# Relus moved from ScalarE to VectorE, the ring cut from 16 to 12 groups with two tiles by single rows in every round, and the target lists loaded behind x

## The chip, the cores and the metric

The kernel runs on one core of a Trainium2 chip. Times are device microseconds (us) of one execution. Five engines run at once, each with its own instruction queue: TensorE (PE, matmuls), VectorE (DVE), ScalarE (ACT), GpSimd (POOL) and SyncE (SP, which only issues transfers). They are ordered by semaphores alone.

## The reference

A graph network of three layers on 12,500 nodes of 128 features and 212,500 edges, sorted by their target node. Normalisation, relu and an encoder come first:

```python
h = x @ enc_w + enc_b
for l in range(3):
    e = edge_attr @ edge_w[l] + edge_b[l]          # 212,500 x 128
    msg = relu(h_list[l][src] + e)
    agg = segment_sum(msg, dst, num_segments=n_nodes)
    z = (1.0 + eps[l]) * h_list[l] + agg
    z = relu(z @ mlp_w1[l] + mlp_b1[l]) @ mlp_w2[l] + mlp_b2[l]
    h_list.append(relu(z))
out = x + concatenate(h_list, axis=1) @ out_w + out_b
```

## The kernel before

Edges are cut into tiles of 128 and tiles into groups of 4: 1661 tiles, 416 groups (the last has one tile). A group's source rows `h[src]` (128 edges x 128 floats a tile) are fetched from a table in HBM into a slot of the ring `rows`, which has 16 slots (`RING`), so 16 groups make a round and a layer has 26 rounds, 25 of them in a loop.

Fetching a tile goes in one of two ways. GpSimd issues one indirect gather for the whole tile (L410); the addresses are made by GpSimd itself. Two tiles of each round go by rows instead: the last tile of groups 13 and 14 (`SHARED_GROUP`, `SYNC_GROUP`). For these SyncE and ScalarE load addresses from the table `row_at` into registers, 16 or 8 at a time (L344, L592), and issue one 512-byte transfer for each row (L347, L595). SyncE takes all 128 rows of group 14 and 48 of group 13, ScalarE the other 80 of group 13, 8 after each of ten relus. A slot may be filled again when TensorE has summed the group that was in it (`agg_done`); GpSimd and SyncE both wait for that.

For each group k TensorE makes the edge terms of group k + 2 in PSUM (`e_terms`, L690), VectorE makes the mask of targets (`one_hot`, L937), adds the terms to the rows (`add_terms`, L951), ScalarE takes the relu of the rows (L605), and TensorE multiplies rows with mask (`window_sums`, L694), which VectorE adds into the aggregate `agg_t` (L947). Nodes are done 512 at a time (a unit), at most one unit in a half-round of 8 groups, as soon as no later edge can reach them: `node_z`, `node_h`, `node_out` on TensorE, their relus on ScalarE (`relu_z` L547, `relu_h` L556), then `node_take` on VectorE (L988 to L994) and the store of the new rows from ScalarE's queue. A layer starts when the last unit of the layer before is stored. The edge attributes come in half-rounds into two buffers `attr`, loaded from ScalarE's queue.

Ahead of the layers, x is loaded in parts on ScalarE's queue, normalised (statistics on VectorE, L811), turned and multiplied by the encoder; copies of the result (L834 on VectorE, L479 on ScalarE) are stored as the first table from SyncE's queue, which also carries the target lists `dst_n` and `dst_i` and the indices `idx`. VectorE finds each group's lowest and highest target (`find_spans`, L838, L839), and from these the tables of bases, units and addresses (`find_units`, ending with L884). SyncE's row transfers and the edge loops wait for these tables.

## Time and profile before

| | |
|---|---|
| time, median of 3 runs | 6133.55 us (6132.04 to 6134.28) |
| the profiled execution's own time | 6146.68 us |
| its span, first to last instruction | 6144.7 us |
| mean granted TensorE clock | 0.58 of full speed |

The page's busy share counts an engine's own instructions. Instructions that only issue a transfer, load a register or wait are not in it: SyncE has none other, so it stands in no list of busy engines and is read from the timeline of its queue. In a row of the timeline the first number is the start in us from the span's start, the second the duration; a bracket is the idle time of the engine just before, and what ended it.

### The profile page before, as it was taken

To read this page: it belongs to the slowest core of one execution; us is meant where nothing else is said; L and a number is where in the kernel's file an instruction comes from. 1 tells how busy PE (TensorE), PEld (TensorE's weight loads), DVE (VectorE), ACT (ScalarE), POOL (GpSimd) and SP (SyncE) were. 2 spreads that over 40 slices of the span, in tenths; PEclk is the share of its full clock that TensorE was granted. 3 is DMA by queue.
4 is the path that set the end of the run, shared out by engine and by line. 5 is a ranking of instruction groups with operands and counts; after the bars stand their busy time and mean duration, and the time that the engine had idled before them with its cause. 6 is when DMAs were issued, how large, how long until landed. Compare 5 with 4: busy or idle time off the path is not lost.

```text
span 6144.7 us, 99522 instructions
## 1 busy us (share of the span) xinstructions
PE 4787.3 (78%) x14396; PEld 2978.2 (48%) x14397; DVE 1650.7 (27%) x4169; ACT 991.8 (16%) x1597; POOL 4607.5 (75%) x4920
## 2 busy tenths in 40 slices
PE   7877777777877777777777777777777777777777
PEld 5544444444444444444444444444444444444444
DVE  6222222222222222222222222222222222222222
ACT  5111111111111111111111111111111111111111
POOL 7777777777777677777777777767777777777776
PEclk8566555555555555555555555555555555555555
DMA  4222222222222222222222222222222222222222
GB/s 143 65 65 66 63 65 65 65 65 65 65 65 63 64 63 65 65 64 64 65 65 65 63 65 65 65 62 63 65 65 65 63 65 65 65 65 64 65 65 60
DMA packets 226384, 408.03 MB, mean 66 GB/s; under 512 B 102513, under 2 KB 125301, under 8 KB 225317
## 3 DMA queue, kind: packets, MB, share of 16 engines
q0 software_dynamic: 154464, 316.65, 18.8%
q10 hardware_dynamic: 38176, 70.63, 3.8%
q1 hardware_dynamic: 33293, 16.92, 1.0%
q14 instruction: 435, 3.56, 0.2%
q8 instruction: 16, 0.26, 0.0%
HBM read 378.11 MB, written 25.69 MB: 66 GB/s over the span
## 4 chain that ended last, share of the span: by engine, by line
POOL 34%; PE 18%; issue 16%; SPq 13%; DMA 10%; DVE 4%; ACT 3%; ACTq 1%; POOLq 0%; DVEq 0%
POOL rows L410 34%; PE bank L694 11%; SPq L347 10%; DMA rows<-h_table,idx 10%; PE bank L690 6%; SPq L344 3%; DVE rows L951 3%; ACT rows L605 3%; ACTq L595 1%; PE bank L713 0%; PE bank L668 0%; PE bank L715 0%; PE bank L660 0%; DMA h_table<-rows 0%; DVE onehot L811 0%
## 5 line engine op out<-in xcount | busy, mean ns | idle before, releaser
L410 POOL DMA_INDIRECT rows<-h_table,idx x4827 | 4570.2, 947 | 1508.8 <-issue 1327.7
L694 PEld LDWEIGHTS bank<-onehot,rows 128*128 128x128 f32 x9966 | 2070.0, 304 | 2728.3 <-ACT rows L605 2617.9
L694 PE MATMUL bank<-onehot,rows 128*128 128x64 f32 x9966 | 2216.5, 397 | 1310.8 <-ACT rows L605 1306.1
L690 PE MATMUL bank<-edgew,attr 65*128 65x512 f32 x2496 | 2217.9, 1001 | 9.1 <-DMA w2s<-w 9.1
L951 DVE TENSOR_TENSOR rows<-bank,rows 128x512 f32<-128x512 f32 x1248 | 861.0, 690 | 3536.1 <-DMA rows<-h_table,idx 3193.7
L605 ACT ACTIVATE rows<-rows 128x512 f32<-128x512 f32 x1248 | 783.6, 628 | 5068.1 <-DVE rows L951 4838.6
L690 PEld LDWEIGHTS bank<-edgew,attr 65*128 65x128 f32 x2496 | 658.5, 307 | 268.8 <-issue 268.8
L937 DVE TENSOR_TENSOR onehot<-bank,dst_rel 128x256 f32<-128x256 f32 x1248 | 518.7, 416 | 204.4 <-issue 204.4
L947 DVE TENSOR_TENSOR agg_t<-bank,agg_t 128x64 f32 x1248 | 271.8, 218 | 648.0 <-PE bank L694 644.6
L734 PE MATMUL bank<-outw,h_t 128*128 128x128 f32 x588 | 150.2, 399 | 0.7 <-ACT h_t L556 0.7
L713 PE MATMUL bank<-agg_t,w1s 128*128 (+1 forms) x150 | 149.1, 1097 | 1.5 <-DVE agg_t L947 1.5
L721 PE MATMUL bank<-hid,w2s 128*128 128x512 f32 x300 | 145.6, 609 | 0.0
L734 PEld LDWEIGHTS bank<-outw,h_t 128*128 128x128 f32 x588 | 142.7, 327 | 1.4 <-ACT h_t L556 1.4
L715 PE MATMUL bank<-agg_t,w1s 128*128 (+1 forms) x150 | 125.1, 932 | 0.0
L547 ACT ACTIVATE hid<-bank,b1s 128x512 f32<-128x512 f32 (+1 forms) x150 | 94.3, 668 | 18.3 <-PE bank L713 9.7
L715 PEld LDWEIGHTS bank<-agg_t,w1s 128*128 128x128 f32 x150 | 50.3, 335 | 74.9 <-issue 74.4
L721 PEld LDWEIGHTS bank<-hid,w2s 128*128 128x128 f32 x300 | 52.3, 196 | 37.1 <-issue 34.4
L994 DVE TENSOR_TENSOR out_acc<-bank,out_acc 128x512 f32 (+1 forms) x75 | 50.5, 674 | 17.6 <-PE bank L734 17.6
L556 ACT ACTIVATE h_t<-bank,b2s 128x512 f32<-128x512 f32 (+1 forms) x75 | 49.9, 666 | 21.4 <-PE bank L721 21.1
L988 DVE COPY h_n<-bank 128x512 f32<-128x512 f32 (+1 forms) x50 | 33.7, 674 | 55.4 <-PE bank L731 52.1
L405 POOL TENSOR_SCALAR rows<-out_acc,rstd,nmr 128x128 f32<-128x128 f32 x75 | 32.6, 454 | 14.5 <-DVE nmr L827 14.5
L668 PEld LDWEIGHTS bank<-outw,hid 128*128 128x128 f32 x200 | 28.6, 209 | 28.2 <-issue 21.0
(85 smaller groups left out, 459.9 us busy)
## 6 DMA issues: line engine op xcount, KB each, us to landing
rows<-h_table SPq DMA_DIRECT2D x13728, 0.5 KB
rows<-h_table ACTq DMA_DIRECT2D x6240, 0.5 KB
rows<-h_table,idx POOLq DMA_INDIRECT x4827, 2.5
attr<-ea_t ACTq DMA_DIRECT2D x155, 256.0 KB
h_table<-h_n ACTq DMA_DIRECT2D x48, 256.0 KB
h_table<-rows SPq DMA_DIRECT2D x24, 256.0 KB, 2.7
out<-out_acc ACTq DMA_DIRECT2D x24, 256.0 KB, 2.2
out_acc<-x_t ACTq DMA_DIRECT2D x4, 1280.0 KB, 11.3
```

The costliest lines, as they stand in the source:

```text
L344: sp.load(at, row_at[u:u + 1, bass.ds(b * EP + first, CHUNK)])
L347: sp.dma_start(row.bitcast(u8), table_row(l, sp, at[i])).then_inc(fetched, 16)
L410: return g.indirect_dma_start(dst, None, h_table[l % 2], bass.IndirectOffsetOnAxis(ap=index, axis=0))
L605: nc.scalar.activation(part, part, ACT.Relu).then_inc(relued, 1)
L690: return nc.tensor.matmul(dst[0:EP, 0:tiles * D], cols, edgew[:, l, 0:tiles * D], start=True, stop=True)
L694: last = nc.tensor.matmul(dst[:, 0:WIN], rows[0:EP, slot, j, :], onehot[0:EP, hot_slot, j, :], start=(j == 0), stop=(j == tiles - 1))
L715: nc.tensor.matmul(zt_ps[:, 0:cols], w1s[:, D:2 * D], moving, start=True, stop=True).then_inc(z_done, 1)
L721: last = nc.tensor.matmul(zh_ps[:, 0:cols], w2s[:, c, :], hid[:, c, 0:cols], start=(c == 0), stop=(c == HC - 1))
L734: last = nc.tensor.matmul(zh_ps[:, j * D:(j + 1) * D], cols[:, j, :], outw[:, l + 1, :], start=True, stop=True)
L937: return v.tensor_tensor(onehot[0:EP, slot, 0:tiles, :], numbers[0:EP, :].unsqueeze(1).broadcast_to([EP, tiles, WIN]), dst_rel[0:EP, bass. ...
L947: return v.tensor_tensor(cols, ps[:, 0:WIN], cols, ALU.add)
L951: return v.tensor_tensor(part, ps[0:EP, 0:tiles * D].rearrange("p (t d) -> p t d", d=D), part, ALU.add)
```

## The change

The relus of the edges (now L1036) and of the node units (L969 to L982) run on VectorE. The add of edge terms and rows writes its result in PSUM (L1034), and the relu reads it there and writes the ring; it waits for the add by a semaphore. ScalarE has no arithmetic left in the layers: it issues rows, the attributes and the stores.

The ring has 12 slots; a round has two halves of 6 groups, and a layer has 34 rounds in full and one of 8 groups. The last tiles of groups 5 and 11 go by rows, in the last round those of groups 5 and 6. SyncE issues 68 rows of each, ScalarE 60, in chunks of up to 32. A layer has 1591 gathers instead of 1609, and 8960 rows instead of 6656 (4760 on SyncE and 4200 on ScalarE, before 4576 and 2080). The padded lists grow from 416 groups to 420 and from 52 half-rounds to 70.

The lists `dst_n`, `dst_i` and `idx` go behind x on ScalarE's queue; the two reductions of `find_spans` stand behind the copies 18 and 20 (`find_end`), and both attribute buffers are loaded ahead.

```diff
@@ -9,8 +9,10 @@
 WIN = 64
 TG = 4
 EP = P
-HB = 8
-RING = 16
+HALVES = ((0, 6), (6, 6))
+HB = 6
+RING = 12
+SLOTS = 16
 UT = 4
 UC = UT * P
...
 NHOT = 4
-SYNC_GROUP, SHARED_GROUP = 14, 13
-SHARED_BY_SYNC = 48
-CHUNK = 16
-ACT_ROWS = 8
+ROW_GROUPS = (5, 11)
+LAST_ROW_GROUPS = (5, 6)
+BY_SYNC = 68
+CHUNKS = {"sync": (24, 24, 20), "act": (32, 28)}
 S0 = 32
 N0 = 4
 
...
@@ -261,6 +262,12 @@
             return nc.s_assert_within(unit - 1, 0, ND - 1, skip_runtime_bounds_check_because=(
                 "the table holds 1 to ND or 0, and 0 is branched around"))
 
+        def row_groups(body):
+            return LAST_ROW_GROUPS if isinstance(body, int) and body == NFULL else ROW_GROUPS
...
             byte = eng.snap(at, donate=True, min_val=0, max_val=(NR * P - 1) * (D * 4))
             return h_bytes[l % 2][bass.ds(byte, D * 4)].rearrange("(a d) -> a d", a=1)
+
+        def fetch_rows(eng, l, b, u, first, chunks, named):
+            for count in chunks:
+                with ExitStack() as held:
+                    at = [held.enter_context(eng.register(f"row_at{next(named)}")) for _ in range(count)]
+                    eng.load(at, row_at[u:u + 1, bass.ds(b * EP + first, count)])
+                    for i in range(count):
+                        row = rows[first + i:first + i + 1, row_groups(b)[u], TG - 1, :]
+                        eng.dma_start(row.bitcast(u8), table_row(l, eng, at[i])).then_inc(fetched_of(b, u), 16)
+                first += count
 
         @block.sync
         def _(sp):
...
                 else:
                     sp.dma_start(h_last[0], made[:, 0:LAST * D]).then_inc(p_stored[i % 4], 16)
-                if i == 8:
-                    sp.dma_start(dst_n, dst_g.rearrange("c (g e) -> c g e", g=GR)).then_inc(s_dst, 16)
-                if i == 10:
-                    sp.dma_start(dst_i, dst_t).then_inc(s_dst_t, 16)
                 if i == 12:
-                    sp.dma_start(idx[0:EP, :], src_t).then_inc(idx_in, 16)
-                    for u, k in enumerate((SYNC_GROUP, SHARED_GROUP)):
+                    for u, k in enumerate(ROW_GROUPS):
                         of_group = src_g.rearrange("(b t) e -> b t e", t=RING * TG)[:, k * TG + TG - 1, :]
-                        sp.dma_start(row_at[u:u + 1, :].rearrange("a (b e) -> a b e", e=EP), of_group.unsqueeze(0))\
-                          .then_inc(row_at_in, 16)
+                        full = row_at[u:u + 1, 0:NFULL * EP].rearrange("a (b e) -> a b e", e=EP)
+                        sp.dma_start(full, of_group[0:NFULL, :].unsqueeze(0)).then_inc(row_at_in, 16)
+                        tile = (NFULL * RING + LAST_ROW_GROUPS[u]) * TG + TG - 1
+                        sp.dma_start(row_at[u:u + 1, NFULL * EP:], src_g[tile:tile + 1, :]).then_inc(row_at_in, 16)
                 if i == 14:
                     sp.dma_start(encb[:, :], enc_b).then_inc(s_par, 16)
...
-                    sp.dma_start(attr[0][0:KA - 1, :], ea_t[:, 0:HB * EP]).then_inc(attr_in[0], 16)
+                    for half, (start, n) in enumerate(HALVES):
+                        sp.dma_start(attr[half][0:KA - 1, 0:n * EP], ea_t[:, start * EP:(start + n) * EP])\
+                          .then_inc(attr_in[half], 16)
                 if 0 <= i - (NI - TG - 2) < TG:
                     j = i - (NI - TG - 2)
                     cols = slice(j * D, (j + 1) * D)
...
-                    freed(SHARED_GROUP)
-                    fetch_rows(b, 1, SHARED_GROUP, SHARED_BY_SYNC, shared_fetched)
-                    freed(SYNC_GROUP)
-                    fetch_rows(b, 0, SYNC_GROUP, EP, sync_fetched)
+                    for u, group in enumerate(row_groups(b)):
+                        freed(group)
+                        fetch_rows(sp, l, b, u, 0, CHUNKS["sync"], named)
 
                 if l == 0:
                     for u in range(4):
...
             for part in range(NPARTS):
                 load_x(act, part)
                 if part == 1:
                     act.dma_start(encw[:, :], enc_w).then_inc(s_enc, 16)
+            act.dma_start(dst_n, dst_g.rearrange("c (g e) -> c g e", g=GR)).then_inc(s_dst, 16)
+            act.dma_start(dst_i, dst_t).then_inc(s_dst_t, 16)
+            act.dma_start(idx[0:EP, :], src_t).then_inc(idx_in, 16)
             act.wait_ge(s_const, N_CONST)
             nc.scalar.activation(first_root[:, :], lneps[:, :], ACT.Sqrt, bias=lneps[:, 0:1])
 
...
+                def load_attr(first, half, n):
+                    act.dma_start(attr[half][0:KA - 1, 0:n * EP], ea_t[:, bass.ds(first * EP, n * EP)])\
+                       .then_inc(attr_in[half], 16)
+
+                def store_unit(b, half):
+                    unit = load_unit(act, b * 2 + half)
+                    with act.If(unit > 0):
+                        (store if l < L - 1 else store_out)(unit_before(unit))
 
                 act.wait_ge(stored, l * NU * 16 + 16)
-                with act.Fori(0, NFULL) as b:
-                    edge_body(b, RING)
-                edge_body(NFULL, REST)
+                for u in range(2):
+                    fetch_rows(act, l, 0, u, BY_SYNC, CHUNKS["act"], named)
+                with act.Fori(0, NFULL - 1) as c:
+                    for half, (start, n) in enumerate(HALVES):
+                        wait_apart(act, e_done, c * RING + (l * NG + start + n + S0))
+                        load_attr((c + 1) * RING + start, half, n)
+                        store_unit(c, half)
+                        wait_apart(act, agg_done, c * RING + (l * NG + ROW_GROUPS[half] + 1 + S0))
+                        fetch_rows(act, l, c + 1, half, BY_SYNC, CHUNKS["act"], named)
+                for half, (start, n) in enumerate(HALVES):
+                    act.wait_ge(e_done, (NFULL - 1) * RING + l * NG + start + n + S0)
+                    load_attr(NFULL * RING + start, half, min(n, REST - start))
+                    store_unit(NFULL - 1, half)
+                    act.wait_ge(agg_done, (NFULL - 1) * RING + l * NG + LAST_ROW_GROUPS[half] + 1 + S0)
+                    fetch_rows(act, l, NFULL, half, BY_SYNC, CHUNKS["act"], named)
...
@@ -833,10 +812,11 @@
                     dve.wait_ge(p_stored[i % 4], i // 4 * 16)
                 v.tensor_copy(p_rows[i % 4], h_ps[i % 2][:, :].rearrange("p (t d) -> p t d", d=D)).then_inc(p_copied_v, 1)
 
+            def find_end(u, op):
+                dve.wait_ge(s_dst, 16)
+                own(v.tensor_reduce(lo[:, u, :], dst_n, AX.X, op))
+
             def find_spans():
-                dve.wait_ge(s_dst, 16)
-                own(v.tensor_reduce(lo[:, 0, :], dst_n, AX.X, ALU.min))
-                own(v.tensor_reduce(lo[:, 1, :], dst_n, AX.X, ALU.max))
                 own(v.tensor_tensor(span[:, :], lo[:, 1, :], lo[:, 0, :], ALU.subtract))
                 own(v.tensor_copy(spans_i[:, 0, :], lo[:, 0, :]))
                 v.tensor_copy(spans_i[:, 1, :], span[:, :]).then_inc(s_span, 1)
...
                     scale_and_shift(part)
+                if i == 18:
+                    find_end(0, ALU.min)
+                elif i == 20:
+                    find_end(1, ALU.max)
...
+                def relu_z(i, cols=UC):
+                    n = l * NU + i
+                    for c, ps in enumerate((zh_ps, zt_ps)):
+                        dve.wait_ge(z_done, n * HC + (c + 1 + N0))
+                        v.tensor_scalar(hid[:, c, 0:cols], ps[:, 0:cols], b1s[:, l * HC + c:l * HC + c + 1], 0.0,
+                                        ALU.add, ALU.max).then_inc(hid_ready, 1)
+
+                def relu_h(i, cols=UC):
+                    n = l * NU + i
+                    dve.wait_ge(h_done, n + (1 + N0))
+                    dve.wait_ge(o_done, n + N0)
+                    dve.wait_ge(seeded, (L - 1) * NU + N0 if l == L - 1 else n + N0)
+                    v.tensor_scalar(h_t[:, 0:cols], zh_ps[:, 0:cols], b2s[:, l:l + 1], 0.0, ALU.add, ALU.max)\
+                     .then_inc(h_ready, 1)
...
-                        add_terms(k, e_ps[k % NE_PS], tiles).then_inc(summed, 1)
-                        if kk == 4 and groups - half * HB >= HB:
+                        per_full = TG - (k in ROW_GROUPS)
+                        per_last = (TG - (k in LAST_ROW_GROUPS)) * (k < REST)
+                        here = TG - (k in row_groups(b))
+                        dve.wait_ge(gathered[k], (b * per_full + (l * (NFULL * per_full + per_last) + here)) * 16)
+                        part = rows[0:EP, k, 0:tiles, :]
+                        total = e_ps[k % NE_PS][0:EP, 0:tiles * D].rearrange("p (t d) -> p t d", d=D)
+                        v.tensor_tensor(total, total, part, ALU.add).then_inc(summed, 1)
+                        dve.wait_ge(summed, first_group + (k + 1 + S0))
+                        v.tensor_scalar(part, total, 0.0, None, ALU.max).then_inc(relued, 1)
+                        if kk in (2, 3, 4) and in_full:
                             with dve.If(unit > 0):
-                                node_take(unit_before(unit))
+                                (relu_z, relu_h, node_take)[kk - 2](unit_before(unit))
                     for k in range(max(groups - 2, 0), groups):
```

How the order of instructions changes, at the three places that the prediction speaks of. The rows are those of the built program, by line, operation and names (out<-in) with the shape; ISA is a register or semaphore instruction.

SyncE's loop over rounds before, from the last chunk of group 13 to the first of group 14: each chunk is a load of addresses and 16 row transfers, and there are 3 chunks of group 13 and 8 of group 14 in a round.

```order
L344 ISA
L344 TENSOR_LOAD row_at
L347 DMA rows<-h_table 1x512 x16
L230 REGISTER_ALU
L344 ISA
L344 TENSOR_LOAD row_at
L347 DMA rows<-h_table 1x512 x16
```

The loop in the changed kernel from its start, a whole half-round: three chunks, then the wait for the next slot.

```order
L379 ISA
L307 ISA
L307 TENSOR_LOAD row_at
L310 DMA rows<-h_table 1x512 x24
L307 ISA
L307 TENSOR_LOAD row_at
L310 DMA rows<-h_table 1x512 x24
L307 ISA
L307 TENSOR_LOAD row_at
L310 DMA rows<-h_table 1x512 x20
L231 REGISTER_ALU
```

A chunk has grown from 16 rows to 24, 24 and 20, a round has 6 chunks and 136 rows instead of 11 and 176.

VectorE in the loop's body, groups 1 and 2 of a round, before (`[waits ...]` names the semaphores that an instruction waits for):

```order
L937 TENSOR_TENSOR onehot<-bank,dst_rel 128x256
L951 TENSOR_TENSOR rows<-bank,rows 128x512 [waits gathered1,e_done]
L937 TENSOR_TENSOR onehot<-bank,dst_rel 128x256
L947 ISA [waits added,agg_done]
L947 TENSOR_TENSOR agg_t<-bank,agg_t 128x64
L951 TENSOR_TENSOR rows<-bank,rows 128x512 [waits gathered2,e_done]
```

The same two groups in the changed kernel, with the unit's first relus behind group 2:

```order
L923 TENSOR_TENSOR onehot<-bank,dst_rel 128x256
L1034 TENSOR_TENSOR bank<-bank,rows 128x512 [waits gathered1,e_done]
L1036 TENSOR_SCALAR rows<-bank 128x512 [waits summed]
L923 TENSOR_TENSOR onehot<-bank,dst_rel 128x256
L933 ISA [waits added,agg_done]
L933 TENSOR_TENSOR agg_t<-bank,agg_t 128x64
L1034 TENSOR_TENSOR bank<-bank,rows 128x512 [waits gathered2,e_done]
L1036 TENSOR_SCALAR rows<-bank 128x512 [waits summed]
L1038 COMPARE_AND_BRANCH
L972 ISA
L973 TENSOR_SCALAR hid<-bank,b1s 128x512 [waits z_done]
```

The add's result now stands in PSUM (`bank`), and the relu of the group comes directly behind it in the same queue.

SyncE's queue ahead of the layers, before: the lists stand between the stores of the first table.

```order
L298 DMA h_table<-rows 128x512 x9
L302 DMA rows<-dst_g 104x2048
L298 DMA h_table<-rows 128x512 x2
L304 DMA rows<-dst_t 128x1664
L298 DMA h_table<-rows 128x512 x2
L306 DMA idx<-src_t 128x1664
L309 DMA row_at<-src_g 1x26x128 x2
```

ScalarE's queue at its start in the changed kernel:

```order
L296 DMA out_acc<-x_t 128x1024
L296 DMA out_acc<-x_t 128x1536
L459 DMA encw<-enc_w 128x128
L296 DMA out_acc<-x_t 128x2560 x4
L460 DMA rows<-dst_g 105x2048
L461 DMA rows<-dst_t 128x1680
L462 DMA idx<-src_t 128x1680
```

The three lists have left the queue of the stores and stand behind the last part of x, ahead of ScalarE's first arithmetic.

## Rows read from the trace of the kernel before

**Rows 1.** The page's first part: busy us (share of the span) and instructions of each engine

```profile
PE 4787.3 (78%) x14396; PEld 2978.2 (48%) x14397; DVE 1650.7 (27%) x4169; ACT 991.8 (16%) x1597; POOL 4607.5 (75%) x4920
```

**Rows 2.** Stretches, L410 alone: bounds, length, GpSimd busy (count), TensorE clock, DMA share, GB/s

```profile
2100.00:4090.00 1990.00, 1504.39 (x1591) 0.58 0.23 65
4130.00:6120.00 1990.00, 1504.37 (x1591) 0.56 0.23 65
```

**Rows 3.** The chain of waits where the three layers end: start, us, what

```profile
2074.31 2.68 DMA rows<-h_table,idx
2077.02 0.70 DVE rows L951
...
2090.07 0.95 POOL rows L410
...
4105.49 0.70 DVE rows L951
...
4118.52 0.95 POOL rows L410
...
6131.95 0.70 DVE rows L951
```

**Rows 4.** SyncE: its lines (ns min/median/max; first, last start) and timeline stretches

```profile
L347 SPq DMA_DIRECT2D rows<-h_table x13728: 224/225/460, 91.7 to 6125.8; - x199
...
L344 SPq TENSOR_LOAD <-row_at x858: 978/1142/1589, 90.4 to 6119.3; - x172
...
2863.11 5.07 SPq L347 DMA_DIRECT2D rows<-h_table  x16
...
2863.11 11.56 SPq L347 DMA_DIRECT2D rows<-h_table  x32
...
400.05 600.03 SPq L347 DMA_DIRECT2D rows<-h_table  x1400
```

**Rows 5.** What SyncE's queue waited for: us in total, times, longest us

```profile
SPq L231 <- PE bank L694: 133.7, 55, 14.4
SPq L365 <- DVEq L885: 32.1, 1, 32.1
```

**Rows 6.** VectorE's register loads of one value and of eight: ns min/median/max

```profile
L258 DVEq TENSOR_LOAD <-unit_at x156: 306/316/354, 122.1 to 6099.8; - x156
...
L1011 DVEq TENSOR_LOAD <-base_row x156: 592/601/615, 122.8 to 6100.4; - x156
```

**Rows 7.** ScalarE: a chunk of 8 rows in the timeline, and its address loads

```profile
2957.25 2.79 ACTq L595 DMA_DIRECT2D rows<-h_table  x8
...
L592 ACTq TENSOR_LOAD <-row_at x780: 542/722/1279, 124.9 to 6110.2; - x195
```

**Rows 8.** Groups of VectorE instructions by line: busy us, mean ns | idle before

```profile
L951 DVE TENSOR_TENSOR rows<-bank,rows 128x512 f32<-128x512 f32 x1248 | 861.0, 690 | 3536.1 <-DMA rows<-h_table,idx 3193.7 <-DMA rows<-h_table 219.6 <-PE bank L690 121.5
...
L988 DVE COPY h_n<-bank 128x512 f32<-128x512 f32 (+1 forms) x50 | 33.7, 674 | 55.4 <-PE bank L731 52.1 <-issue 3.2
```

**Rows 9.** Timeline ahead of the layers: a list on SyncE's queue, VectorE's copies and reductions

```profile
29.93 0.45 SPq L302 DMA_DIRECT2D rows<-dst_g  x1
...
38.24 0.69 DVE L834 COPY rows<-bank 128x512 f32<-128x512 f32 x1 [2.59 <-DMA h_table<-rows]
...
44.87 0.69 DVE L834 COPY rows<-bank 128x512 f32<-128x512 f32 x1 [1.08 <-DMA h_table<-rows]
...
50.36 0.69 DVE L834 COPY rows<-bank 128x512 f32<-128x512 f32 x1 [3.04 <-PE bank L653]
...
55.91 2.28 DVE L838 TENSOR_REDUCE lo<-rows 104x4 f32<-104x2048 int32 x1
58.22 2.29 DVE L839 TENSOR_REDUCE lo<-rows 104x4 f32<-104x2048 int32 x1
```

**Rows 10.** Timeline of VectorE's tables, and one gather of GpSimd beside them

```profile
78.96 1.45 DVE L859 TENSOR_TENSOR rows<-later_lo,ends 1x1248 f32<-1x1248 f32 x1
...
88.37 1.88 DVE L884 TENSOR_SCALAR row_at<-row_at 2x3328 int32<-2x3328 int32 x1
...
86.53 3.84 POOL L410 DMA_INDIRECT rows<-h_table,idx  x1 [0.30 <-issue]
```

More of the change, by code:

```diff
@@ L47, in gnn_kernel @@
     NGP = NTE // TG
-    NB = NGP // HB
-    NBU = NG // HB
+    NB = NGP // RING * 2
+    NBU = NFULL * 2 + sum(REST >= start + n for start, n in HALVES)
     L = w1.shape[0]
@@ L338, in far_pass @@
                         sp.dma_start(far_attr[0:KA - 1, :], ea_t[:, bass.ds(g * EP, EP)]).then_inc(f_attr, 16)
-                def fetch_rows(b, u, group, count, fetched):
-                    for first in range(0, count, CHUNK):
-                        with ExitStack() as held:
-                            at = [held.enter_context(sp.register(f"sync_at{next(named)}")) for _ in range(CHUNK)]
-                            sp.load(at, row_at[u:u + 1, bass.ds(b * EP + first, CHUNK)])
-                            for i in range(CHUNK):
-                                row = rows[first + i:first + i + 1, group, TG - 1, :]
-                                sp.dma_start(row.bitcast(u8), table_row(l, sp, at[i])).then_inc(fetched, 16)
                 def fetch_body(b):
@@ L430, in _ @@
                         g.wait_ge(idx_in, 16)
-                    if l == 0 and group == HB:
+                    if l == 0 and group == 8:
                         g.wait_ge(s_ready, 1)
@@ L435, in _ @@
                     tiles = min(TG, NTR - group * TG)
-                    if slot in (SYNC_GROUP, SHARED_GROUP):
+                    if slot in row_groups(group // RING):
                         tiles = TG - 1
@@ L589, in fetch_rows @@
-                def fetch_rows(b, first):
-                    with ExitStack() as held:
-                        at = [held.enter_context(act.register(f"act_at{next(named)}")) for _ in range(ACT_ROWS)]
-                        act.load(at, row_at[1:2, bass.ds(b * EP + first, ACT_ROWS)])
-                        for i in range(ACT_ROWS):
-                            row = rows[first + i:first + i + 1, SHARED_GROUP, TG - 1, :]
-                            act.dma_start(row.bitcast(u8), table_row(l, act, at[i])).then_inc(shared_fetched, 16)
@@ L597, in edge_body @@
-                def edge_body(b, groups):
-                    for k in range(groups):
-                        half, kk = k // HB, k % HB
-                        if kk == 0 and groups - k >= HB:
-                            unit = load_unit(act, b * 2 + half)
-                        tiles = real_tiles(b, k)
-                        act.wait_ge(summed, b * RING + (l * NG + k + 1 + S0))
-                        part = rows[0:EP, k, 0:tiles, :]
-                        nc.scalar.activation(part, part, ACT.Relu).then_inc(relued, 1)
-                        if kk == 1:
-                            load_next_attr(b, half)
-                        if kk in (2, 3, 5) and groups - half * HB >= HB:
-                            with act.If(unit > 0):
-                                (relu_z if kk == 2 else relu_h if kk == 3 else
-                                 store if l < L - 1 else store_out)(unit_before(unit))
-                        if k == 0 and not (isinstance(b, int) and b == 0 and l == 0):
-                            wait_apart(act, agg_done, b * RING + (l * NG + SHARED_GROUP + 1 + S0 - RING))
-                        if k < (EP - SHARED_BY_SYNC) // ACT_ROWS:
-                            fetch_rows(b, SHARED_BY_SYNC + k * ACT_ROWS)
@@ new lines, in _ @@
+                for half, (start, n) in enumerate(HALVES):
[4 more added lines that the diff above has]
+                    fetch_rows(act, l, NFULL, half, BY_SYNC, CHUNKS["act"], named)
+                for half, (start, n) in enumerate(HALVES):
+                    if REST >= start + n:
+                        store_unit(NFULL, half)
+                    if l < L - 1:
+                        act.wait_ge(e_done, NFULL * RING + l * NG + min(start + n, REST) + S0)
+                        load_attr(start, half, n)
@@ L761, in edge_body @@
                     for k in range(groups):
-                        half, kk = k // HB, k % HB
-                        if kk == 0 and groups - k >= HB:
+                        half, kk = in_half(k)
+                        in_full = groups >= sum(HALVES[half])
+                        if kk == 0 and in_full:
                             unit = load_unit(pe, b * 2 + half)
@@ L851, in find_units @@
                 cur = 0
-                own(v.tensor_reduce(later_lo[cur][:, 0:NB], base_row[:, :].rearrange("a (b g) -> a b g", g=HB), AX.X,
-                                    ALU.min))
+                in_rounds = base_row[:, :].rearrange("a (b r) -> a b r", r=RING)
+                low = later_lo[cur][:, 0:NB].rearrange("a (b h) -> a b h", h=2)
+                for half, (start, n) in enumerate(HALVES):
+                    own(v.tensor_reduce(low[:, :, half], in_rounds[:, :, start:start + n], AX.X, ALU.min))
                 reach = 1
```

83 lines of the change are left out of this document (31 added, 52 removed).

## The prediction

> **What bounds the kernel now.** I read the page's list of busy engines first. TensorE shows 78%, GpSimd 75%, VectorE 27% [rows 1]; two engines near three quarters say little by themselves, so the next view is GpSimd's gathers stretch by stretch. In 1990 us of layer 1 there stand 1591 of them, 1.251 us each with no hole, the same in layer 2 [rows 2]. A round of the ring is 62 gathers, 77.6 us. The reader is to see a metronome: GpSimd never waits for a slot, so the busy share under-reads it (the time between two gathers is its own). The chain of waits at the layers' ends confirms it: the last full group's gather lands 2.68 us after its issue, VectorE adds it at 2077.0 (4105.5, 6132.0 in the later layers), and some 13 us later the next layer's first gather starts, at 2090.1 and 4118.5 [rows 3]. From first gather to last add, layer 1 takes 2015.4 us and layer 2 2013.4.
>
> The second reading is SyncE's queue, which is in no list of busy engines. It issues 176 single rows a round. A chunk of 16 rows spans 5.07 us; two chunks span 11.56, so a chunk comes every 6.49 [rows 4]. Within a chunk a row costs (5.07 - 0.225) / 15 = 0.323 us; the rest is the load of 16 addresses, 1.142 us [rows 4]. In layer 0 SyncE starts at 91.7, 32 us after GpSimd, because it waits 32.1 us for VectorE's tables [rows 4, 5]; it runs behind and issues 1400 rows in 600 us, 75.4 us a round [rows 4]. Eleven chunks make 71.4 of these; 4.0 are the loop's branch, two waits and small stalls. So SyncE alone needs 75.4 of GpSimd's 77.6: its waits for free slots add up to only 133.7 us over the run [rows 5]. It is nearly as tight as GpSimd.
>
> **Gathers.** Two tiles of 48 by rows instead of two of 64: a layer keeps 34 x 46 + 27 = 1591 gathers instead of 1609. 18 x 1.251 = 22.5 us less for GpSimd in each layer. From first gather to the landing of the last full group it would then need 1589 x 1.251 + 2.7 = 1990.5 us.
>
> **SyncE's rows.** 136 a round in chunks of 24, 24, 20, twice. An address more in a load costs (601 - 316) / 7 = 41 ns by VectorE's loads of one and of eight values [rows 6]. Chunk of 24: 6.49 + 8 x (0.323 + 0.041) = 9.40; of 20: 6.49 + 4 x 0.364 = 7.95. Six chunks: 53.5 us. The remainder of 4.0 stays whole (57.5 a round) or shrinks with the rows to 3.1 (56.6); I take 3.6, since the branch stays and the stalls shrink: 57.1. GpSimd's round is 46 x 1.251 = 57.5. The two are now level, and what decides is the layer's end. The last round has only 8 groups, and its tiles by rows, 5 and 6, stand next to the end. From SyncE's first row to its last are 34 x 57.1 + 52.3 = 1994 us (the last round without its branch, wait and first load). Its rows have no landing time in these views; I take the gather's 2.7, for a smaller transfer (below it nothing, above it a microsecond or so). So the last full group is complete 1996.7 us after SyncE's first row, 6 us after GpSimd's own.
>
> **Layers 1 and 2.** SyncE begins with the gathers, a load of eight more addresses later: 0.3. Layer 1: 2015.4 becomes 1997.0, -18.4; layer 2: 2013.4 becomes 1997.0, -16.4.
>
> **Layer 0.** SyncE starts when the tables are ready. Two things come earlier. The two reductions of the targets, 2.28 + 2.29 us, leave the stretch after the copies; they go behind copies 18 and 20, into gaps where VectorE waits for TensorE (3.04 us before the copy at 50.36); if they overfill the second gap, a few tenths come back. And its copies no longer wait 2.59 and 1.08 us for stores that stood behind the target lists on SyncE's queue, which starts them at 29.93 [rows 9]; the lists now go behind x on ScalarE's. Together 8.2 us. Against it, the tables grow: the addresses from 3328 to 4480 elements, 1.88 to 2.5 us [rows 10]; the comparison from 1248 to 1680, 1.45 to 1.9 [rows 10], its sum alike, and two doubling steps more: 2.1 in all. Ready 6.1 us earlier, first row 0.3 for the larger load: 91.7 becomes 85.9. Plus 1996.7: the last group is complete at 2082.6, against 2077.0. Layer 0 gets slower by 5.6 us, although GpSimd has fewer gathers in it: SyncE's late start, which a slack of 2 us a round paid back before, stays to the end.
>
> **The relus.** Nearest row for PSUM to SBUF on VectorE: a copy of the same size, 674 ns; ScalarE had a like time, and the add keeps its 690 [rows 8]. 1248 x 0.674 + 225 x 0.674 = 993 us more on VectorE, 1651 becomes 2644, 43%. What hides it: a group lasts 4.8 us and VectorE has under half of it. The relu now waits for its own add; behind it in the queue stand the next mask and the addition into the aggregate, and TensorE waits for those no earlier than before. Cover gone, it would be 0.7 us a group, 290 a layer. At a layer's end the chain is the same length (add, relu, sums, node steps): 0.
>
> **ScalarE.** 60 rows a half-round: at 2.79 us for 8, 20.9; its load of 8 addresses is 0.722 [rows 7], so of 32 and 28 some 3.2 together; with attributes, a store and waits 27 at most, of 28.8. Covered, by little. In round 0 its rows start only after its own encoder work and come a few us late, while VectorE, after the same encoder work, is itself behind the gathers.
>
> **Sum.** +5.6 - 18.4 - 16.4 = -29 us on the profiled 6146.7 (span 6144.7 and 2 around it), 13 above the median of 6133.55. I carry the difference over: 6104.
>
> **A page on queues.** SyncE's row takes 0.323 us of issue [rows 4]; for 512 bytes that is what sets the pace. The Trainium skill, DMA: Bandwidth & Descriptors, section Issuing engines are not separate DMA queues, says that issuing from several engines saves only sequencer time, usually small beside the transfer; by that SyncE would bound nothing and the first rival below would be the result. The traced 75.4 us a round in layer 0, without a wait, speaks against it here.
>
> **Rivals.**
> *GpSimd stays the bound.* SyncE at its 56.6: layers 1 and 2 end with GpSimd (-24.9, -22.9), layer 0 at 85.9 + 34 x 56.6 + 52.3 + 2.7 = 2065 (-12): -59, 6074. For it: stalls that scale; against: the branch doesn't. 0.17.
> *It does nothing.* SyncE at 57.4: 10 us a layer more than forecast, -29 + 30 = 0: 6134. For it: the 4.0 kept nearly whole. 0.13.
> *Slower: SyncE's rows cost more beside a ScalarE that issues twice as densely.* Place: lines of single rows, every round. 9 ns a row is 1.2 us a round, 42 a layer, +126: about 6230. It decides from 0.28 us a round, 2 ns a row. For it: 120 of ScalarE's rows in 57 us instead of 80 in 78. Against: SyncE's 75.4 a round have ScalarE's chunks of 2.79 us in them already [rows 4, 7]. 0.15.
> *VectorE's relus hold up GpSimd.* While VectorE ran its SBUF-only steps, the tables at 86.4 to 90.3, one gather took 3.84 us instead of 0.95 [rows 10]. At 0.67 us of standstill for each of 1248 relus: +840, near 6940. Against: copies and adds with an operand in PSUM run all through the 1591 evenly spaced gathers [rows 2, 8], and the new add writes PSUM so that the relu reads it there. 0.04.
> The Trainium skill says the same in GPSIMD Engine Reference, section 1 Specifications: the interfaces are shared, with contention for VectorE steps in a 2-port mode or with two SBUF inputs.
>
> **How the numbers follow.** Forecast 0.51, its own range 6083 to 6125 (0.2 us a round either way). The range over all runs from the first rival's 6074 to the high bound, 57.5 a round: 0.4 x 34 = 14 a layer, +41, 6145; with a microsecond for the landing, 6073 to 6146. It leaves out the two slower cases. Within 0.2% (12 us, about what a measurement can tell) lie the second rival and the forecast's upper edge: 0.18. Faster 0.62, slower 0.20.
>
> **What would show it.** Gathers still 1.251 apart: relus harmless. SyncE near 57.1 a round with almost no wait for slots in any layer; VectorE's last full group released by a row, not by a gather, in all layers; layer 0 the only one that gains nothing; first row near 86. Wrong if SyncE waits for slots in layers 1 and 2 (then it is faster), or if its round exceeds 57.4.

## The result, and the profile after

The changed kernel takes 6239.28 us (6236.83 to 6242.41, 8 runs) where the kernel before takes 6133.57 in the same comparison: ratio 1.0173, interval 1.0162 to 1.0184. The forecast was 6104, its range 6073 to 6146. It is 106 us slower, outside the range and on the other side.

The page of the changed kernel: busy time by engine, the instruction queue's traffic, and the chain that ended last, by engine and by line.

```profile
PE 4713.7 (75%) x14396; PEld 3085.2 (49%) x14397; DVE 2680.3 (43%) x5645; ACT 77.3 (1%) x124; POOL 4546.5 (73%) x4866
...
q14 instruction: 572, 4.68, 0.2%
...
SPq 46%; POOL 24%; issue 22%; PE 4%; DMA 3%; DVE 1%; ACTq 0%; ACT 0%; DVEq 0%
SPq L310 36%; POOL rows L420 24%; SPq L307 10%; DMA rows<-h_table,idx 2%; PE bank L672 1%; PE bank L668 1%; PE bank L646 0%; DVE bank L1034 0%; DVE rows L1036 0%; DMA rows<-h_table 0%; PE bank L638 0%; ACTq L310 0%; DMA h_table<-rows 0%; PE bank L691 0%; PE bank L699 0%
```

VectorE stands at the 43% that was forecast. The chain, however, runs for almost half its length through SyncE's queue. The same stretches of GpSimd as in [rows 2], with the columns named there:

```profile
63.00:2053.00 1990.00, 1467.01 (x1550) 0.57 0.25 64
2190.00:4180.00 1990.00, 1499.37 (x1589) 0.57 0.26 65
4240.00:6230.00 1990.00, 1501.19 (x1591) 0.56 0.26 65
```

In layers 1 and 2 GpSimd does a whole layer's gathers in 1990 us, as forecast: the relus don't disturb it. Only in layer 0 it stands still. What follows the gathers is read from the chain at the layers' ends, which answers to [rows 3]:

```profile
2173.36 1.20 DMA rows<-h_table
2174.64 0.71 DVE bank L1034
...
2186.67 0.94 POOL rows L420
...
4231.45 0.71 DVE bank L1034
...
4243.15 0.94 POOL rows L420
...
6229.16 4.76 DMA rows<-h_table
...
6234.01 0.71 DVE bank L1034
```

Each layer's last full group is released by a row of SyncE's, as forecast, but at 2174.6 instead of 2082.6, and then 2056.8 us later instead of 2010.1 (1997.0 and 13.1 from the add to the next layer), and then 2002.6 instead of 2010.1. Against the forecast's own course the layers are off by +92.0, +46.8 and -7.5 us: 131 in all, the whole miss in the profiled execution (6248.5 against 6146.7 - 29 = 6117.7). Layer 2's time came near the forecast; what differs between three layers with the same code is the question.

SyncE's timeline gives each layer's pace, as the last line of [rows 4] did (start, length, rows issued):

```profile
599.88 600.25 SPq L310 DMA_DIRECT2D rows<-h_table  x1368
...
2799.95 600.25 SPq L310 DMA_DIRECT2D rows<-h_table  x1393
...
4300.02 360.03 SPq L310 DMA_DIRECT2D rows<-h_table  x890
```

With 136 rows a round that is 59.7 us in layer 0, 58.6 in layer 1 and, in a stretch of layer 2 that is almost free of waits, 55.0. The forecast was 57.1. The rows themselves go at one pace: from a round's first row to its last, 52.9, 52.9 and 52.6 us in the three layers. So the difference lies between rounds. One line's instructions in three short stretches, one from each layer (duration in ns min/median/max, first and last start): the loop's branch, the first instruction of the next pass, and for layer 0 what follows it.

```profile
L379 SPq COMPARE_BRANCH  x1: 45/45/45, 804.4 to 804.4; - x1
L379 SPq FUSED_REGOPS  x1: 50/50/50, 806.9 to 806.9; - x1
...
L307 SPq FUSED_REGOPS  x1: 52/52/52, 807.1 to 807.1; - x1
L307 SPq TENSOR_LOAD <-row_at x1: 1592/1592/1592, 809.1 to 809.1; - x1
...
L379 SPq COMPARE_BRANCH  x1: 45/45/45, 3236.2 to 3236.2; - x1
L379 SPq FUSED_REGOPS  x1: 50/50/50, 3239.5 to 3239.5; - x1
...
L379 SPq COMPARE_BRANCH  x1: 45/45/45, 5597.3 to 5597.3; - x1
L379 SPq FUSED_REGOPS  x1: 50/50/50, 5597.5 to 5597.5; - x1
```

Nothing is waited for at these places, and yet the return costs 2.5 us in layer 0, and 2.0 more three instructions later, ahead of the load; 3.3 in layer 1 (3.1 in its median pass); 0.2 in layer 2. Going through a pass instruction by instruction shows where it comes from. A pass is 290 instructions, and inside it there are small stalls exactly 128 instructions apart: behind the 3rd, 131st and 259th instruction in layer 0, the 33rd, 161st and 289th in layer 1, the 63rd and 191st in layer 2. They measure 0.34 us in layers 0 and 1 and 0.13 in layer 2. These marks cut the code into blocks of 128 instructions; the loop touches four blocks in layers 0 and 1 and three in layer 2. The instruction queue's transfers (packets, MB, share) in 600 us of each layer (from 500, 2600 and 5000 us on) say the same:

```profile
q14 instruction: 107, 0.88, 0.5%
...
q14 instruction: 55, 0.45, 0.2%
...
q14 instruction: 4, 0.03, 0.0%
```

A packet is 0.88 MB / 107 = 8.2 KB, 64 bytes for each of 128 instructions. Where a loop stands in four blocks, its code is fetched anew in every pass: layer 1's 55 packets in some 10 passes are five a pass. In layer 0 there are twice as many packets as in layer 1 because ScalarE's loop of 276 instructions has four blocks there too, and returns in 2.4 us; in layers 1 and 2 it has three and returns in 0.2. The kernel before shows the mark as well: its loop of 380 instructions touches four blocks in every layer and returns in 2.45 us.

The prologue missed too. GpSimd's first gather comes at 62.97 instead of 59.26, SyncE's first row at 91.6, where 85.9 was forecast. The transfers up to 62 us (GB/s in 40 slices, then KB and us from issue to landing), the third copies of ScalarE and of VectorE, and the first gather:

```profile
GB/s 0 180 396 431 416 423 429 423 423 423 428 395 252 295 353 397 422 399 279 186 180 169 169 112 223 23 334 19 174 171 171 144 55 253 346 254 288 202 186 261
...
rows<-dst_g ACTq DMA_DIRECT2D x1, 840.0 KB, 20.6
...
idx<-src_t ACTq DMA_DIRECT2D x1, 840.0 KB, 24.4
```

```profile
25.46 0.58 ACT L490 COPY rows<-bank 128x512 f32<-128x512 f32 x1 [2.36 <-DMA h_table<-rows]
...
31.18 0.69 DVE L813 COPY rows<-bank 128x512 f32<-128x512 f32 x1 [5.04 <-PE bank L631]
...
62.97 1.14 POOL L420 DMA_INDIRECT rows<-h_table,idx  x1 [7.76 <-DMA h_table<-rows]
```

The lists land only 20 to 24 us after their issue: they share the transfer engines, which then move some 420 GB/s, with the last of x and with the first stores of the table. ScalarE's third copy waits 2.4 us for such a store and comes at 25.5 (21.9 before). TensorE's next products wait for the work behind it on ScalarE, and VectorE's third copy waits 5.0 us for TensorE: it comes at 31.2, where it came at 26.0 before.

### The profile page after: what moved, and what is told of

Its sections match the earlier page's. It is cut to its first block, busy times and chain, and to the rows that moved or that the text cites. A ratio compares the mean times of both kernels' runs of the same rounds, so it can differ in the third digit from the quotient of the medians.

```text
span 6246.7 us, 113095 instructions
## 1 busy us (share of the span) xinstructions
PE 4713.7 (75%) x14396; PEld 3085.2 (49%) x14397; DVE 2680.3 (43%) x5645; ACT 77.3 (1%) x124; POOL 4546.5 (73%) x4866
## 4 chain that ended last, share of the span: by engine, by line
SPq 46%; POOL 24%; issue 22%; PE 4%; DMA 3%; DVE 1%; ACTq 0%; ACT 0%; DVEq 0%
SPq L310 36%; POOL rows L420 24%; SPq L307 10%; DMA rows<-h_table,idx 2%; PE bank L672 1%; PE bank L668 1%; PE bank L646 0%; DVE bank L1034 0%; DVE rows L1036 0%; DMA rows<-h_table 0%; PE bank L638 0%; ACTq L310 0%; DMA h_table<-rows 0%; PE bank L691 0%; PE bank L699 0%
## 5 line engine op out<-in xcount | busy, mean ns | idle before, releaser
L420 POOL DMA_INDIRECT rows<-h_table,idx x4773 | 4509.8, 945 | 1664.7 <-issue 1418.0
L672 PEld LDWEIGHTS bank<-onehot,rows 128*128 128x128 f32 x9966 | 2150.5, 308 | 2617.3 <-DVE rows L1036 2099.5
L672 PE MATMUL bank<-onehot,rows 128*128 128x64 f32 x9966 | 2168.5, 394 | 1433.6 <-DVE rows L1036 1427.6
L668 PE MATMUL bank<-edgew,attr 65*128 65x512 f32 x2496 | 2268.7, 1027 | 63.4 <-DMA attr<-ea_t 53.7
L1034 DVE TENSOR_TENSOR bank<-bank,rows 128x512 f32<-128x512 f32 x1248 | 868.7, 696 | 2183.8 <-DMA rows<-h_table,idx 1107.0
L1036 DVE TENSOR_SCALAR rows<-bank 128x512 f32<-128x512 f32 x1248 | 861.8, 691 | 42.8
L668 PEld LDWEIGHTS bank<-edgew,attr 65*128 65x128 f32 x2496 | 682.0, 315 | 377.0 <-issue 377.0
L973 DVE TENSOR_SCALAR hid<-bank,b1s 128x512 f32<-128x512 f32 (+1 forms) x150 | 109.2, 738 | 200.3 <-PE bank L691 161.7
L693 PEld LDWEIGHTS bank<-agg_t,w1s 128*128 128x128 f32 x150 | 50.3, 335 | 74.9 <-issue 74.4
L981 DVE TENSOR_SCALAR h_t<-bank,b2s 128x512 f32<-128x512 f32 (+1 forms) x75 | 55.3, 737 | 62.2 <-PE bank L699 62.2
L691 PEld LDWEIGHTS bank<-agg_t,w1s 128*128 128x128 f32 x150 | 40.8, 332 | 2.0 <-issue 2.0
```

The source lines that it names most:

```text
L420: return g.indirect_dma_start(dst, None, h_table[l % 2], bass.IndirectOffsetOnAxis(ap=index, axis=0))
L668: return nc.tensor.matmul(dst[0:EP, 0:tiles * D], cols, edgew[:, l, 0:tiles * D], start=True, stop=True)
L672: last = nc.tensor.matmul(dst[:, 0:WIN], rows[0:EP, slot, j, :], onehot[0:EP, hot_slot, j, :], start=(j == 0), stop=(j == tiles - 1))
L691: nc.tensor.matmul(zh_ps[:, 0:cols], w1s[:, 0:D], moving, start=True, stop=True).then_inc(z_done, 1)
L1034: v.tensor_tensor(total, total, part, ALU.add).then_inc(summed, 1)
L1036: v.tensor_scalar(part, total, 0.0, None, ALU.max).then_inc(relued, 1)
```

## The experiments

Theory of place: a loop whose code stands in three blocks of 128 instructions returns in 0.2 us, one that touches a fourth pays a fetch in every pass, and where the loop stands is set by how many instructions lie ahead of it on its queue. Rivals: the return is slow because of what else moves in a layer, or because another queue frees its slot late.

**SyncE's loops moved by 80 instructions.** The code of the three layers stands one behind the other on the queue, so what is put ahead of layer 0 moves all three loops.

```diff
                         fetch_rows(sp, l, b, u, 0, CHUNKS["sync"], named)
 
+                for _ in range(80 if l == 0 else 0):
+                    sp.sem_inc(padded, 1)
                 if l == 0:
                     for u in range(4):
                         sp.wait_ge(p_stored[u], (NI + 3 - u) // 4 * 16)
```

> 80 instructions that only raise an unused semaphore stand ahead of SyncE's layer 0; nothing else differs from the changed kernel. Theory of place: SyncE's loop of 290 instructions returns slowly (2.5 us, and 2.1 us more three instructions later in layer 0; 3.1 + 0.3 us in layer 1; 0.2 us in layer 2) because the stalls inside it, 128 instructions apart, mark blocks of code, and in layers 0 and 1 it touches four of them, in layer 2 three. The 80 instructions move the first mark in the loop from 3, 33 and 63 to 51, 81 and 111, so that all three loops touch three blocks: return 0.2 us in all layers, SyncE's round near 55 us in layers 0 and 1, GpSimd the bound again with 57.5 us a round. From the first gather of a layer to the first of the next 1990.5 + 13 = 2003.5 us instead of 2123.7 and 2056.5: 6239 - 173 = 6066 us. Rival, traffic: the return is slow because of what else moves in layers 0 and 1; instructions that do nothing change nothing, 6239. Rival, order of the queues: SyncE is held up by a slot that ScalarE's or TensorE's lateness frees late; also 6239.

6090.28 us (6089.71 to 6091.74), ratio to before 0.9930 (0.9913 to 0.9946). The marks stand at 51, 81 and 111, the return is 0.22, 0.23 and 0.21 us, and 80 instructions that do nothing are worth 149 us. From this kernel's page and SyncE's timeline in layer 0:

```profile
q14 instruction: 251, 2.06, 0.1%
...
POOL 47%; ACTq 24%; issue 22%; PE 3%; DMA 2%; DVE 1%; SPq 1%; ACT 0%; DVEq 0%
```

```profile
600.10 599.84 SPq L311 DMA_DIRECT2D rows<-h_table  x1458
```

SyncE has left the chain (46% to 1%) and its round is 56.0 us, with waits for slots in it. Instructions that do nothing change neither what moves nor who frees a slot, so traffic and the order of the queues fall as causes. 24 us of the expected gain are missing. Some 9 of them are an error of the expectation: it read the gain of 173 from the profiled execution of the changed kernel, 6248.5 us, and took it off the median, 6239. The others lie in layer 0, which takes 2020.8 us from its first gather to the next layer's instead of 2003.5 (layer 1: 2003.1), and the chain names the place, ScalarE's queue.

**The control: 128 instructions.** The same lines with 128.

> The control: 128 instead of 80 such instructions. Theory of place: 128 more instructions put every mark back where it was (3, 33 and 63), so the returns stay at 2.5 + 2.1, 3.4 and 0.2 us, and the time at 6239, within 8 us. If it is instead the mere number of instructions ahead, or SyncE's start, that the 80 change, this kernel is faster too, near 6066.

6245.81 us (6244.66 to 6247.30), 1.0182 (1.0165 to 1.0199). Marks and returns are those of the changed kernel, and the time is within 7 us of its. It is the place, not the number.

**The dose.**

```diff
+                for _ in range((0, 30, 30)[l]):
+                    sp.sem_inc(padded, 1)
```

> The dose: 30 such instructions ahead of SyncE's layer 1 and 30 ahead of layer 2, none ahead of layer 0. Theory of place: the first mark stands 3 instructions behind the loop's start in all three layers, each return costs 2.5 + 2.1 us, and every layer takes the 2081.7 us from first to last row that layer 0 takes: 39.5 us more in layer 1, 97 us more in layer 2, 6239 + 136 = 6375 us. Rival, traffic: layer 2 stays at 1985 us whatever stands ahead of it, 6239.

6364.82 us (6355.41 to 6373.30), 1.0372 (1.0354 to 1.0389); 10 less than expected. All three layers return in 2.6 and 2.0 us and go at 59.8 us a round.

**The edge: 127 instead of 128.**

> 127 instead of 128 instructions that do nothing ahead of SyncE's layer 0, to find the edge of the rule by one instruction. The first marks move to 4, 34 and 64. In layer 1 the loop's last instruction, its branch, then is the last of a third block, where with 128 it was the first of a fourth. Theory of place: layer 1 returns in 0.2 instead of 3.4 us and takes some 1986 us from first to last row instead of 2042, layers 0 and 2 stay as they are: 6246 - 56 = 6190 us. Rival: a loop that ends at the very edge is not held, since the next block is already being fetched; then layer 1 stays, 6246.

6142.07 us (6139.08 to 6147.14), 1.0014 (1.0004 to 1.0024): one instruction less is worth 104 us, twice what was expected. Layer 1 came as expected, its marks at 34 and 162 and its return at 0.2. The other half is layer 0, which was expected to stay. One line's instructions at a return in layer 0, as above:

```profile
L382 SPq COMPARE_BRANCH  x1: 50/50/50, 847.3 to 847.3; - x1
L382 SPq FUSED_REGOPS  x1: 50/50/50, 849.7 to 849.7; - x1
...
L308 SPq FUSED_REGOPS  x1: 52/52/52, 849.9 to 849.9; - x1
L308 SPq TENSOR_LOAD <-row_at x1: 1591/1591/1591, 850.0 to 850.0; - x1
```

The fetch after the branch is still paid, 2.4 us. The second stall is gone: the first mark now stands behind the load of addresses instead of ahead of it, and the load's 1.6 us cover the fetch of the next block; 0.35 is left there.

**ScalarE's loop moved as well.**

```diff
+                if i == 12:
+                    for _ in range(40):
+                        act.sem_inc(padded, 1)
                 act.wait_ge(h0_enc, i + 1)
                 if i >= 2:
                     act.wait_ge(o0_done, i - 1)
```

> The kernel with 80 instructions ahead on SyncE, and 40 more that do nothing on ScalarE, between two of its encoder steps where it waits 13 us. Theory of place, on ScalarE: its loop of 276 instructions touches four blocks of 128 in layer 0 and returns in 2.6 us there, in 0.2 us in layers 1 and 2; ScalarE, which starts its rows some 24 us after SyncE, needs 56.15 us a round and does not catch up, so layer 0 ends 13 us later than its gathers (25.9 us from the last gather to the next layer instead of 13). With 40 instructions more all three loops touch three blocks; ScalarE's round falls to some 53 us, it catches up, and the 13 us go: 6090 - 13 = 6077 us. Rival: the late end of layer 0 comes from ScalarE's late start or from the landing of the rows; 6090, within 3.

6080.70 us (6078.16 to 6082.66), 0.9913 (0.9897 to 0.9930), 9.6 less than with SyncE's loops alone. ScalarE's return in layer 0, in the kernel with the 80 instructions:

```profile
L585 ACTq COMPARE_BRANCH  x1: 50/50/50, 837.8 to 837.8; - x1
L585 ACTq FUSED_REGOPS  x1: 56/56/56, 840.2 to 840.2; - x1
```

and with 40 more on its own queue:

```profile
L588 ACTq COMPARE_BRANCH  x1: 45/45/45, 810.3 to 810.3; - x1
L588 ACTq FUSED_REGOPS  x1: 50/50/50, 810.5 to 810.5; - x1
```

Its round falls from 56.1 to 53.7 us over the first ten, and from the last gather of layer 0 to the next layer it is 16.7 us instead of 25.9. The 15 us that are left to the 6066 expected first are mostly the error of that expectation: from one profiled execution to the other, 6248.5 to 6078.2, the gain is 170 us of the expected 173.

**ScalarE's loop alone.** The 40 instructions without the 80.

> The changed kernel with the 40 instructions on ScalarE alone, none on SyncE. Theory: ScalarE's return in layer 0 falls from 2.4 to 0.2 us, but SyncE's loop still sets the round (59.8 us in layer 0), so the time stays near 6239, within 8 us. Rival: both queues add up in layer 0; some 12 us less, 6227.

6244.69 us (6243.52 to 6246.71), 1.0181 (1.0164 to 1.0198). ScalarE's cost is there, but hidden as long as SyncE's loop is slower. The instruction queue's packets from 500 to 1100 us, 107 in the changed kernel, are 54 here and 57 with SyncE's loops alone moved: each loop fetches its half.

**The lists back between the stores**, behind `i == 8`, `10` and `12` on SyncE's queue as before, with 77 instructions so that the loops stand at the same marks.

> The kernel with the 80 instructions, but the three lists go back between SyncE's stores, behind the 9th, 11th and 13th as before (77 instructions ahead, since the three lists are now on this queue). Theory of the lists: behind x they fill the transfer engines until 28 us and make the first stores late, which holds up the copies (one waits 5.0 us at 31.2) and puts the first gather at 63.0 instead of 59.3; back on SyncE's queue the first gather comes near 59.3 and the time is 3.7 us shorter than that of the kernel with the 80 instructions, near 6062. Rival: the 3.7 us come from the reductions that now stand between the copies; then the first gather stays at 63 and the time is the same.

6087.22 us (6085.32 to 6092.69), 0.9927 (0.9910 to 0.9944). The first gather comes at 58.9 instead of 62.0; the time is 3.1 us less, but the runs of the two kernels overlap. The same with both loops placed:

> The same on both queues, and the lists back between SyncE's stores (77 instructions ahead on SyncE instead of 80). If the gains add up: 3 us less than with the lists behind x, near 6074 us, GpSimd the bound in all three layers, each 1986 us from the first gather to the last and 13 to 17 us to the next. Rival: the earlier start is used up by the rows, which still start near 90; then the same as with the lists behind x.

6079.03 us (6076.04 to 6080.08), 0.9908 (0.9891 to 0.9925), the fastest kernel here; 1.7 less than with the lists behind x, again with overlapping runs. Here the first gather is at 60.4. That the lists cost a microsecond or three is likely; it isn't settled.

**The reductions back behind the copies**, both loops placed, lists behind x.

```diff
             def find_spans():
+                find_end(0, ALU.min)
+                find_end(1, ALU.max)
...
-                if i == 18:
-                    find_end(0, ALU.min)
-                elif i == 20:
-                    find_end(1, ALU.max)
```

> The kernel with both loops placed (80 and 40 instructions), the lists behind x, and the two reductions of the targets moved back behind the last copy. By the forecast's step the reductions, 2.28 us each, then lie on the way to the tables: SyncE's first row comes 4.6 us later (95 instead of 90.4). The time stays within 4 us of 6081, since SyncE and ScalarE now gain 1.3 to 2.4 us a round on GpSimd and pay the late start back. Rival: the late start stays to the layer's end, 6085.

6085.03 us (6083.63 to 6086.89), 0.9922 (0.9905 to 0.9939), 4.3 more than 6080.70. By the time alone the two expectations hardly part; the trace parts them. SyncE's first row comes at 96.8 instead of 90.4, and layer 1's first gather at 2077.9 instead of 2071.1: the late start stays to the layer's end, as the rival had it. GpSimd's waits from 60 to 400 us (total, times, longest), with the reductions early and then late, tell why:

```profile
POOL rows L423 <- PE bank L678: 4.0, 9, 1.5
```

```profile
POOL rows L423 <- PE bank L678: 8.9, 4, 8.0
```

The late tables are not paid back later, since GpSimd itself has to wait: after 12 groups, at 123 us, the ring of 12 is full, and the first group isn't summed yet. With 16 slots, a round of 77.6 us instead of 57.5, it had 20 us more.

**The kernel before with its loops placed** (48, 26 and 26 instructions ahead of SyncE's three layers).

> The kernel before, with 48, 26 and 26 instructions that do nothing ahead of SyncE's layers 0, 1 and 2. Its loop of 380 instructions touches four blocks in every layer (first marks at 46, 72 and 98) and returns in 2.45 us; it is moved so that it stands in exactly three (first mark at 126). Theory of place: the return falls to 0.2 us in all layers, SyncE's round from 75.4 to 73, and SyncE waits longer for slots; the time stays within 6 us of 6133, since GpSimd needs 77.6 a round. If SyncE bounded the kernel before, it would gain up to 25 x 2.3 = 57 us in each layer. Rival for the rule: three full blocks are not held; the return stays at 2.45.

6134.49 us (6132.68 to 6135.81), 1.0000 (0.9991 to 1.0010). The return falls to 0.2 us in all layers: three blocks are held even when the loop fills 380 of their 384 instructions. What SyncE's queue waits for, against 133.7 in [rows 5]:

```profile
SPq L232 <- PE bank L697: 350.0, 65, 14.0
```

The kernel before was bound by GpSimd, and SyncE's slow return cost it nothing.

**The relus of the edges alone, in the kernel before.**

```diff
-                        act.wait_ge(summed, b * RING + (l * NG + k + 1 + S0))
-                        part = rows[0:EP, k, 0:tiles, :]
-                        nc.scalar.activation(part, part, ACT.Relu).then_inc(relued, 1)
+                        wait_apart(act, summed, b * RING + (l * NG + k + 1 + S0))
...
-                        add_terms(k, e_ps[k % NE_PS], tiles).then_inc(summed, 1)
+                        part = rows[0:EP, k, 0:tiles, :]
+                        total = e_ps[k % NE_PS][0:EP, 0:tiles * D].rearrange("p (t d) -> p t d", d=D)
+                        v.tensor_tensor(total, total, part, ALU.add).then_inc(summed, 1)
+                        dve.wait_ge(summed, first_group + (k + 1 + S0))
+                        v.tensor_scalar(part, total, 0.0, None, ALU.max).then_inc(relued, 1)
```

> The kernel before, with the relus of the edges alone moved to VectorE in the form of the change (the add writes PSUM, the relu reads it there); ring, rows, lists and the units' relus stay as before. Theory: VectorE rises from 27% to about 41%, the gathers stay 1.25 us apart, the time stays within 8 us of 6133. Rival: each relu on VectorE holds up GpSimd; at 0.1 us for each of 1248 relus the time is 125 us longer, and the gathers' mean distance rises by 0.026 us.

6135.55 us (6133.71 to 6137.28), 1.0001 (0.9992 to 1.0011), VectorE at 41%, the gathers as dense as in [rows 2] (columns as there):

```profile
2100.00:4090.00 1990.00, 1503.96 (x1594) 0.58 0.25 65
```

## Why the prediction was wrong, step by step

**What bounds the kernel before**: right. GpSimd, with SyncE close behind it; SyncE's loop made 2.3 us a round faster gave nothing.

**Gathers, relus**: right. 1.25 us a gather in layers 1 and 2, 1591 a layer; VectorE at 43%; the relus alone cost nothing.

**SyncE's rows**: here it failed, in the sentence "The remainder of 4.0 stays whole (57.5 a round) or shrinks with the rows to 3.1 (56.6); I take 3.6". The six chunks at 53.5 us held up (first row to last 52.6 to 52.9 us, where the forecast has 52.3); the remainder came out at 59.7 - 53.5 = 6.2 us in layer 0, 5.1 in layer 1 and 1.5 in layer 2, outside both bounds in each. The bounds rest on the belief that the loop's branch costs what it cost before, whatever loop it closes. The 4.0 of before held a return of 2.45 us and three stalls of 0.34, which are the price of a loop in four blocks. The changed loop has 90 instructions fewer, could stand in three blocks, and by where it landed does so in layer 2 alone. In layer 0 its first mark fell 3 instructions behind the branch's target, so that the second block was waited for as well; in layer 1 its branch was the single instruction in the fourth block. From the first row to the last, layer 0 took 2081.8 us and layer 1 2042.2, where 1994 was forecast: 88 and 48 us of the +92.0 and the +46.8. The late start of layer 0 adds 5.7, and the rows' landing takes some 1.5 off in each.

The Trainium skill, Runtime: NRT & Kernel Launch, section Instruction fetch mechanics, warns of this kind of stall: a taken branch whose target has left the engine's instruction memory has to wait for a fetch. The trace agrees, with 2.4 to 3.3 us a return. Its sizes, blocks of 256 instructions and two of them held, are not those of these runs, which show marks 128 apart and three blocks held; the measurement decides.

In layer 2 the step failed the other way, and the nearly right time is luck. SyncE, at 55.0 us a round, waited for slots, which the forecast names as a sign of being wrong, and GpSimd set the pace; SyncE's rows took 1984.8 us from first to last instead of 1994. Its waits for slots over the whole run (us in total, times, longest), 62.7 us of them in layer 2:

```profile
SPq L232 <- PE bank L672: 68.1, 40, 5.4
```

The time came near because the forecast had put the two queues level, at 57.1 and 57.5 us a round.

**The slower rival**, rows that cost more beside a denser ScalarE, gave nearly the time (6230) for a reason that did not happen: the rows kept their pace. The rival that leaves GpSimd the bound (6074) is what the kernel does once both loops are placed, 6081.

**ScalarE** ("27 at most, of 28.8"): 28.1 a half-round in layer 0. It was hidden only because SyncE was slower; with SyncE's loops placed it cost 9.6 us, since ScalarE starts its rows some 28 us after SyncE (118.3 against 90.4) and has to catch up.

**Layer 0's start**: wrong by 5.7 us. The reductions did leave the way, as the last experiment on them shows; but the lists behind x delayed the first stores: the step counted only the stall that they took off SyncE's queue, not the transfers that they met behind x. That SyncE's lateness stays to the layer's end was right in effect; that GpSimd, too, runs into a full ring of 12 at 123 us was not seen.

**The layers' ends** were near enough: 12.0 and 11.7 us from the last add to the first gather, against 13.0. The rows' landing, 2.7 by the forecast, was 1.2 where SyncE came last by far and 4.8 where gathers were still under way.

## What to carry to other kernels

A loop's return is a price of its own: read it from the trace in every instance of the loop, between the branch and the next instruction, and count the instructions of a pass between the small stalls to see how many blocks it touches. Before believing that a change made a loop's work slower, move the loop by some instructions that do nothing; and keep loops on the queues that bind short enough to stand in the held blocks wherever they land. A change that edits a queue ahead of a loop moves the loop, and comparing two such kernels needs the loops at the same place.

## What the runs showed of the hardware

- On SyncE's and ScalarE's queues code comes in blocks of 128 instructions (8.2 KB a packet). Loops of 276 to 380 instructions that stand in three blocks return in 0.2 us and show 0.11 to 0.14 at a mark, even when they nearly fill all three (380 of 384); passes that touch four return in 2.4 to 3.1 us (medians by layer) and mostly show 0.3 to 0.4 at a mark.
- A mark 3 short instructions behind the target costs 2.0 us more; behind a load of 1.6 us it costs 0.35.
- One instruction more or less ahead of a loop changed the kernel's time by 104 us (1.7%).
